# Order and split of one pair slot in a fused vision tower with routed experts: kbd, norms, routing, projection

### What is the reference?

```python
h = tok(x)                          # shifted patches and wavelet patches, layer norm, matmul
h = h + attn(layernorm(h))          # windows of 3 tokens at 4 scales, gelu, summed, projected
h = h + ffn(layernorm(h))

# ffn: T = 49 tokens of one image, D = 192, 12 heads of 16, 8 experts, HID = 768, top 2
xn = layernorm(x)                   # a norm of an already normed row
q, k, v = xn @ qkv_w.T + qkv_b
o = softmax(q @ k.T * 16 ** -0.5) @ v
x = x + (o @ proj_w.T + proj_b)
xn2 = layernorm(x)
logits = xn2 @ w_gate
top_vals, top_idx = top_k(logits, 2)
gates = softmax(top_vals)
for each expert e: out += gate[e] * (gelu(xn2 @ W1[e] + b1[e]) @ W2[e] + b2[e])
return x + out
```

### What does the change do?

All of it is in the slot functions of `Heads`, with two values of `const` and one of `acc` to match:

- PE raises a new semaphore, a_kk, after q and k; then comes the projection of lag 3, and v behind it. DVE's kbd waits for a_kk, ACT's qT and vbd still for a_qkv, after v.
- DVE reads the statistics of pair t right after the logits, and aggregates them right behind the subtraction of lag 2. The token norm stands directly behind kbd. Then come the residual (with a new wait for the c_r of the pair before), the one-hots, the second statistics, the sum, the second aggregate, and only then reciprocal and `on`.
- The scaling of the second norm goes from DVE to ACT, behind the exponential, as x times scale plus bias. For the bias POOL computes one more column, minus mean times reciprocal root (`st[:, 9:10]`), behind one more drain, ahead of c_r.
- Routing: the two one-hots are one instruction. C_EI is now -1 on partitions without a token, so the mask is not multiplied. `acc` starts with C_ER in its first partition, so the first row of an area is already in the ranks and its addition goes; the final count subtracts it. The exponential of the gates takes both top values itself (scale -1, bias), at the end of ACT's slot, and `m8` has two buffers.

```diff
 (gpsimd, lag 3)
-                g.tensor_tensor(st[:, 8:9], st[:, 8:9], mhalf, ALU.pow).then_inc(self.c_r, 1)
+                g.tensor_tensor(st[:, 8:9], st[:, 8:9], mhalf, ALU.pow)
+                pool.drain()
+                g.tensor_scalar(st[:, 9:10], st[:, 6:7], st[:, 8:9], -1.0, ALU.mult, ALU.mult).then_inc(self.c_r, 1)
...
 (clear)
         put(self.acc[:], 0.0)
+        g.tensor_copy(self.acc[0:1], self.const[0:1, C_ER:C_ER + E])
+        pool.drain()
...
 (vector)
             if n6 is not None:
+                m8 = self.m8[:, item(6)[1]]
+                if not isinstance(n6, int) or n6 > 1:
+                    dve.wait_ge(self.d_eg, n6 - 1)
                 dve.wait_ge(self.d_lg, n6 + 1)
                 v.tensor_copy(lg[:], pe1[:, 3, 256:256 + E]).then_inc(self.d_lgo, 1)
+            if n0 is not None:
+                v.bn_stats(self.bn[:, 0], row(hall, n0))
             dve.drain()
...
             if n0 is not None:
-                v.bn_stats(self.bn[:, 0], row(hall, n0))
-            if n4 is not None:
-                dve.wait_ge(self.c_r, n4 + 1)
-                dve.wait_ge(self.d_src, n4)
-                v.tensor_scalar(xn, row(x2, n4), st[:, 6:7], st[:, 8:9], ALU.subtract, ALU.mult).then_inc(self.c_x, 1)
-            dve.drain()
+                v.bn_aggr(st[:, 0:2], self.bn[:, 0]).then_inc(self.a_var, 1)
             if n6 is not None:
-                v.max_index(self.i8[:], self.m8[:], lg[:])
-                dve.wait_ge(self.d_eg, n6)
-                v.tensor_tensor(st[:, 12:13], self.m8[:, 1:2], self.m8[:, 0:1], ALU.subtract)
-            if n0 is not None:
-                v.bn_aggr(st[:, 0:2], self.bn[:, 0]).then_inc(self.a_var, 1)
+                v.max_index(self.i8[:], m8, lg[:])
             dve.drain()
...
             if n1 is not None:
-                dve.wait_ge(self.a_qkv, n1 + 1)
+                dve.wait_ge(self.a_kk, n1 + 1)
...
-            dve.drain()
-            if n6 is not None:
-                for k in range(2):
-                    v.tensor_scalar(self.oh[:, k], const[:, C_EI:C_EI + E], self.idx[:, k:k + 1], const[:, C_VAL:C_VAL + 1],
-                                    ALU.is_equal, ALU.mult)
-                dve.drain()
-                v.tensor_tensor(self.ohs[:], self.oh[:, 0], self.oh[:, 1], ALU.add).then_inc(self.d_oh, 1)
...
             if n3 is not None:
+                dve.wait_ge(self.c_r, n3)
                 dve.wait_ge(self.c_proj, n3 + 1)
                 v.tensor_tensor(row(x2, n3), row(x2, n3), pe1[:, 2, 256:256 + D], ALU.add)
-                dve.drain()
+            dve.drain()
+            if n6 is not None:
+                v.tensor_tensor(self.oh[:], const[:, C_EI:C_EI + E].unsqueeze(1).to_broadcast([P, 2, E]),
+                                self.idx[:].unsqueeze(2).to_broadcast([P, 2, E]), ALU.is_equal)
+            if n3 is not None:
                 v.bn_stats(self.bn[:, 1], row(x2, n3))
+            dve.drain()
+            if n6 is not None:
+                v.tensor_tensor(self.ohs[:], self.oh[:, 0], self.oh[:, 1], ALU.add).then_inc(self.d_oh, 1)
+            if n3 is not None:
+                v.bn_aggr(st[:, 6:8], self.bn[:, 1]).then_inc(self.c_var, 1)
...
-            if n3 is not None:
-                v.bn_aggr(st[:, 6:8], self.bn[:, 1]).then_inc(self.c_var, 1)
...
-                v.tensor_tensor(t[:, 0], self.pt1[:, 1, 0:E], const[:, C_ER:C_ER + E], ALU.add)
+                v.tensor_tensor(t[:, 1:3], self.oh[:], self.pt1[:, 1:2, 0:E].to_broadcast([P, 2, E]), ALU.mult)
                 v.tensor_tensor(self.acc[:], self.acc[:], self.ohs[:], ALU.add)
-                dve.drain()
-                v.tensor_tensor(t[:, 1:3], self.oh[:], t[:, 0:1].to_broadcast([P, 2, E]), ALU.mult)
...
 (scalar, behind the exponential of lag 2)
+            if n4 is not None:
+                act.wait_ge(self.d_src, n4)
+                act.wait_ge(self.c_r, n4 + 1)
+                f(self.xn[:, item(4)[1]], self.x2[:, bass.ds(n4, 1), :].rearrange("p o d -> p (o d)"), ACT.Identity,
+                  bias=self.st[:, 9:10], scale=self.st[:, 8:9]).then_inc(self.c_x, 1)
...
-            if n6 is not None:
-                act.wait_ge(self.d_oh, n6 + 1)
-                f(self.egs[:, bass.ds(n6, 1)], self.st[:, 12:13], ACT.Exp).then_inc(self.d_eg, 1)
...
 (scalar, end of the slot)
+            if n6 is not None:
+                act.wait_ge(self.d_oh, n6 + 1)
+                m8 = self.m8[:, item(6)[1]]
+                f(self.egs[:, bass.ds(n6, 1)], m8[:, 0:1], ACT.Exp, bias=m8[:, 1:2], scale=-1.0).then_inc(self.d_eg, 1)
...
 (tensor)
-                            mm(pp[0:H2, g, m * P:(m + 1) * P], self.wqk[:, h, g * D + m * H2:g * D + (m + 1) * H2],
-                               self.xT2[:, h], start=(h == 0), stop=(h == 1))
+                            last = mm(pp[0:H2, g, m * P:(m + 1) * P], self.wqk[:, h, g * D + m * H2:g * D + (m + 1) * H2],
+                                      self.xT2[:, h], start=(h == 0), stop=(h == 1))
+                last.then_inc(self.a_kk, 1)
+            if n3 is not None:
+                pe.wait_ge(self.c_out, n3 + 1)
+                mm(pe1[:, 2, 256:256 + D], self.onT[:, 0], self.wproj[:, 0], start=True, stop=False)
+                mm(pe1[:, 2, 256:256 + D], self.onT[:, 1], self.wproj[:, 1], start=False, stop=True).then_inc(self.c_proj, 1)
+            if n1 is not None:
                 for h in range(2):
                     last = mm(pp[:, 0, 256:256 + D], self.xT2[:, h], self.wqk[:, h, 2 * D:3 * D], start=(h == 0), stop=(h == 1))
                 last.then_inc(self.a_qkv, 1)
```

More of the change, by code:

```diff
@@ L400, in __init__ @@
         self.lg = sb("lg", [P, E])
-        self.m8 = sb("m8", [P, E])
+        self.m8 = sb("m8", [P, 2, E])
         self.i8 = sb("i8", [P, E], U32)
@@ L428, in __init__ @@
         self.a_var, self.a_r, self.a_x, self.a_xh, self.a_T, self.a_xT = sem("a_var"), sem("a_r"), sem("a_x"), sem("a_xh"), sem("a_T"), sem("a_xT")
-        self.a_qkv, self.a_q, self.a_v, self.a_k, self.b_s, self.b_sub = sem("a_qkv"), sem("a_q"), sem("a_v"), sem("a_k"), sem("b_s"), sem("b_sub")
+        self.a_kk, self.a_qkv, self.a_q, self.a_v, self.a_k, self.b_s, self.b_sub = sem("a_kk"), sem("a_qkv"), sem("a_q"), sem("a_v"), sem("a_k"), sem("b_s"), sem("b_sub")
         self.b_ex, self.b_pT, self.b_pTo, self.b_pv, self.b_on = sem("b_ex"), sem("b_pT"), sem("b_pTo"), sem("b_pv"), sem("b_on")
@@ L603, in slot @@
         def slot(item):
-            n0, n1, n2, n3, n4, n6 = (item(lag) and item(lag)[0] for lag in (0, 1, 2, 3, 4, 6))
-            if n4 is not None:
-                xn = self.xn[:, item(4)[1]]
+            n0, n1, n2, n3, n6 = (item(lag) and item(lag)[0] for lag in (0, 1, 2, 3, 6))
             lg = self.lg
@@ L618, in slot @@
             if n6 is not None:
-                v.max(self.m8[:], lg[:])
+                v.max(m8, lg[:])
             dve.drain()
@@ L698, in vector @@
         js, ers = const[:, C_J:C_J + NT], const[:, C_ER:C_ER + E]
-        v.tensor_copy(cnt, pe1[:, 3, 0:E])
+        v.tensor_tensor(cnt, pe1[:, 3, 0:E], ers, ALU.subtract)
         dve.drain()
@@ L781, in slot @@
         def slot(item):
-            n0, n1, n2, n3, n5, n6 = (item(lag) and item(lag)[0] for lag in (0, 1, 2, 3, 5, 6))
+            n0, n1, n2, n3, n4, n5, n6 = (item(lag) and item(lag)[0] for lag in (0, 1, 2, 3, 4, 5, 6))
             if n3 is not None:
@@ L909, in slot @@
                 last.then_inc(self.c_nT, 1)
-            if n3 is not None:
-                pe.wait_ge(self.c_out, n3 + 1)
-                mm(pe1[:, 2, 256:256 + D], self.onT[:, 0], self.wproj[:, 0], start=True, stop=False)
-                mm(pe1[:, 2, 256:256 + D], self.onT[:, 1], self.wproj[:, 1], start=False, stop=True).then_inc(self.c_proj, 1)
             if n2 is not None:
@@ L1781, in lay_out @@
     c[:, C_EPS:C_EPS + 2] = EPS
-    c[:, C_EI:C_EI + E] = np.arange(E)
     real = (p % B) < T
+    c[:, C_EI:C_EI + E] = np.where(real[:, None], np.arange(E)[None], -1)
     c[:, C_VAL] = real
```

### What does the profiler show before the change?

One profiled execution on the slowest core, in us unless ns is written; L12 is line 12 of the kernel. 1 busy time (PEld: TensorE's weight loads), 2 busy tenths in 40 slices (PEclk: granted clock), 3 DMA queues, 4 the chain that ended last, 5 costly groups with the idle time before them and its releaser, 6 DMA issues.

```text
span 1174.5 us, 24133 instructions
## 1 busy us (share of the span) xinstructions
PE 1012.2 (86%) x6992; PEld 868.3 (74%) x6993; DVE 668.7 (57%) x1777; ACT 457.7 (39%) x1140; POOL 553.2 (47%) x1061
## 2 busy tenths in 40 slices
PE   6969999999997987699998988888529999999960
PEld 4858898899875654487777777777429999999960
DVE  5465576485545788556777777777632222222216
ACT  1233233324113444434555555555213443444424
POOL 1485677586521222314566666666513334443330
PEclk9989999999998999799888898889659999999995
DMA  9447552561101500205400000000011111111119
GB/s 350 167 176 304 221 234 102 220 270 64 38 11 37 85 1 1 56 2 213 150 16 15 15 15 15 13 13 19 24 52 30 44 42 44 34 44 44 44 33 255
DMA packets 41702, 103.10 MB, mean 88 GB/s; under 512 B 7046, under 2 KB 28656, under 8 KB 38837
## 3 DMA queue, kind: packets, MB, share of 16 engines
q1 hardware_dynamic: 30085, 88.86, 21.9%
q0 software_dynamic: 5760, 9.68, 2.4%
q10 hardware_dynamic: 5808, 3.96, 1.1%
HBM read 86.30 MB, written 18.32 MB: 89 GB/s over the span
## 4 chain that ended last, share of the span: by engine, by line
PE 33%; issue 22%; POOLq 19%; DVE 9%; POOL 8%; DMA 4%; ACT 2%; DVEq 2%; SPq 1%; ACTq 0%
PE pe L1612 15%; POOLq L559 6%; PE pe L1621 4%; POOLq L537 3%; POOLq L526 2%; POOL xs_d L529 2%; DMA x<-yy_d 2%; POOL hall L540 1%; POOLq L510 1%; POOLq L549 1%; POOL xn L532 1%; DVE sc L316 1%; PE pe L183 1%; PE pe L184 1%; PE pp L895 1%
## 5 line engine op out<-in xcount | busy, mean ns | idle before, releaser
L1612 PE MATMUL pe<-wm,xm 128*128 128x193 f32 x1008 | 174.3, 332 | 1.5 <-DVEq L1416 1.5
L1612 PEld LDWEIGHTS pe<-wm,xm 128*128 128x128 f32 x1008 | 168.5, 193 | 5.8 <-issue 4.0
L841 ACT ACTIVATE hT<-pe,eb 128x128 f32<-128x128 f32 x336 | 92.7, 375 | 147.5 <-PE pe L965 147.5
L978 PE MATMUL pp<-w2s,hT 128*128 x672 | 118.5, 326 | 0.0
L978 PEld LDWEIGHTS pp<-w2s,hT 128*128 128x128 f32 x672 | 107.9, 190 | 0.2
L962 PE MATMUL pe<-xsT,ew 128*128 128x128 f32 x672 | 90.0, 285 | 3.5 <-ACT xsT L831 3.5
L762 DVE TENSOR_TENSOR ys<-pp,b2s 128x192 f32<-128x192 f32 x56 | 20.0, 358 | 123.4 <-PE pp L978 123.4
L962 PEld LDWEIGHTS pe<-xsT,ew 128*128 128x128 f32 x672 | 81.6, 196 | 8.8 <-ACT xsT L831 4.1
L529 POOL DMA_INDIRECT xs_d<-xsrc,dst x64 | 65.7, 1027 | 39.7 <-issue 39.7
L555 POOL DMA_INDIRECT yy_d<-ys,yix x56 | 57.2, 1021 | 46.4 <-issue 46.4
L895 PE MATMUL pp<-xT,wqk 128*96 128x128 f32 x512 | 76.8, 315 | 0.9 <-ACT xT L808 0.9
(11 more groups left out here) (267 smaller groups left out, 2229.9 us busy)
## 6 DMA issues: line engine op xcount, KB each, us to landing
xm<-in_xm SPq DMA_DIRECT2D x7, 2688.0 KB, 15.8
raw<-in_xwa SPq DMA_DIRECT2D x7, 1792.0 KB, 7.4
raw<-in_xwb SPq DMA_DIRECT2D x7, 1536.0 KB, 10.8
x<-in_x SPq DMA_DIRECT2D x4, 1536.0 KB, 8.6
xs<-xs_d SPq DMA_DIRECT2D x56, 96.5 KB, 1.9
x<-yy_d SPq DMA_DIRECT2D x8, 672.0 KB
w1s<-in_W SPq DMA_DIRECT2D x1, 4608.0 KB, 15.2
w2s<-in_W SPq DMA_DIRECT2D x1, 4608.0 KB, 25.3
```

Source lines behind the costliest of these rows:

```text
L841: last = f(self.hT[:, u, c], pe1[:, 2 * u + c % 2, (c // 2) * ROWS:(c // 2 + 1) * ROWS], ACT.Gelu, bias=self.b1[:, u, c:c + 1])
L978: last = mm(pp[:, u, 0:D], self.hT[:, u, n], self.w2s[:, bass.ds(e, 1), n * D:(n + 1) * D].rearrange("p o d -> p (o d)"), start=(n == 0), ...
L1612: mm(y[:, 0:D + 1], cell(q, c), wm[:, q, c], start=(q + c == 0), stop=(q == 3 and c == KC - 1))
```

### How long did it take before?

| | |
|---|---|
| time, median of 3 runs (lowest to highest) | 1175.44 us (1174.78 to 1179.16) |
| profiled execution: time, span | 1176.3 us, 1174.5 us |
| PE busy | 1012.2 us, 86% |
| PE weight loads busy | 868.3 us, 74% |
| DVE busy | 668.7 us, 57% |
| POOL busy | 553.2 us, 47% |
| ACT busy | 457.7 us, 39% |
| mean granted TensorE clock | 0.907 of full |
| share of the chain that ended last: PE, issue, POOL's sequencer | 33%, 22%, 19% |

### Did it help?

The kernel now needs 1.2% less time.

| | before | after |
|---|---|---|
| time, median | 1175.11 us (1174.38 to 1179.16, 4 runs) | 1161.61 us (1160.26 to 1164.37, 4 runs) |
| ratio after / before | | 0.988 (95% interval 0.986 to 0.990) |
| profiled execution: time, span | 1176.3, 1174.5 | 1160.92, 1159.1 |
| granted clock, whole span | 0.907 | 0.924 |

The kernel is 13.5 us faster in the medians, 15.4 in the two profiled spans. Where the 15.4 come from, by the starts of POOL's L507 and of the expert stage's first transposes: 10.4 in the 24 full slots (243.75 to 233.37 us), 3.0 in the seven slots before them (69.14 to 66.12), 0.2 behind them. The rest, 1.8, lies ahead of the slots (1.6: the first L507 starts at 495.60 before and 493.97 after) and among the experts, in code that the change hardly touches.

What follows compares the result with a forecast made beforehand. Two wait rings, through POOL and PE, bound the slot; cutting both leaves POOL's queue: 9.20 + 0.34 + 0.08 = 9.62 us. 24 × (10.16 − 9.62) = 13.0, plus 2: 15 off 1176.3, less 0.9: 1160.4 us, range 1153 to 1169.5.

Steps and rivals of the forecast that it cites:

- POOL's ring: Slot loop: wait ring L538, L630, L637, L507 through POOL and DVE closes at 9.9 us, 0.7 of it outside POOL.
- Step 3: DVE: first norm's statistics and aggregate earlier; ready about 8.4 us into POOL's slot, ahead of the 9.5 when wanted.
- 4: Second norm's scaling from DVE to ACT: 0.45 us, in 1.43 us of ACT idle; covered on both sides, costing nothing.
- the PE ring: Slot loop: v, kbd, one-hots, token norm, xh, transposes L938, next scores; 9.97 us a slot, cut to 8.9.
- Steps 1 and 2: PE and DVE: kbd starts about 0.75 us sooner, token norm directly behind kbd; the PE ring loses 1.05 us.
- Step 7: DVE's new wait for c_r ahead of L662, before the residual: c_r can't be late in a full slot.
- Step 6: POOL's new drain and TENSOR_SCALAR: 0.34 us a slot, bounds 0.33 and 0.69.
- rival A: POOL pays 0.69 us for the new instruction, or waits as much for ACT's scaling: period 9.97, 1169 us; chance 0.12.
- The allowance of 0.08 a slot for the clock: Full slots: added to POOL's 9.54 us for slots where the clock holds the PE ring above that, giving 9.62.
- Fill and tail: Slots before and behind the full ones: two without a scatter give 1 us each, 2; the last seven 0.
- B: TensorE: new idle drops the mean clock to 0.75, PE ring reaches 9.9 to 10.0 us; 1170 us, chance 0.10.
- C: TensorE: clock falls to 0.70, ring 10.4, with onT's wait 10.7 us; 12 us slower, 1188; chance 0.06.

Runs made afterwards that it cites:

- e1: Changed kernel with the second norm's scaling and first norm's statistics and aggregate back in old DVE order, without the new POOL instruction: 1168.2 us.
- e2: Changed kernel with kbd waiting for v again, projection at its old place and token norm behind the one-hots: 1161.68 us.
- e4: Changed kernel with the stream's residual sum moved from POOL to the end of DVE's slot: 1150.88 us.
- e5: e4 with kbd waiting for v, projection at its old place and token norm behind the one-hots: 1157.61 us.
- e7: e4 with only the token norm back behind the one-hots: 1151.69 us.
- e3: Changed kernel without POOL's new drain and TENSOR_SCALAR, leaving out the second norm's mean (incomplete result): 1149.37 us.
- e9: Changed kernel with POOL's new step, drain and TENSOR_SCALAR, done twice: 1173.4 us.
- e8: e4 with the two products of POOL's first norm made one TENSOR_SCALAR: 1150.21 us.
- e6b: e4 with only the projection back behind the transposes of lag 5, repeated with more rounds: 1151.12 us.
- e4b: e4 repeated with more rounds, residual sum on DVE in the changed kernel: 1149.08 us.
- e10: Changed kernel with a second drain right behind the new one on POOL: 1163.95 us.
- e6: e4 with only the projection back behind the transposes of lag 5, first comparison: 1155.78 us.

### Why was the prediction right, and where it was not?

- The bound. POOL's ring, closed through L538, the scaling, the aggregate and L507, was read rightly. e1 leaves it in place and gets 9.93 us with L507 waiting; the forecast of that ring was 9.9. The 1.02 us of each wait in the prediction include the 3.73 ahead of the first full slot; inside the 24 slots it was 0.91.
- Step 3 and 4, which open that ring, carry the result: e2 has them alone and the whole gain. "Shortening one ring alone would give little" failed. I followed the PE ring in one slot of 9.97 us and took it for the ring of every slot. That slot ran at half clock from 672 to 675, through scores and q/k. In e2, with the old PE order, most slots fit under POOL's 9.68; behind the first three the longest are two of 9.97 us. The excess over POOL's own 9.9 in the earlier trace rows was 0.2 us a slot, and that much, with the shorter routing, is what e1 takes off.
- Steps 1 and 2. The 1.05 us less of PE ring were not needed at 9.72. They count from there down: about 7 us between e4 and e5, of which the norm's place holds 2.6 to 2.9 by e7. kbd did not start at the end of q and k, as step 1 had it, in most slots: only 7 of 24 kbd waited for them. In the slot shown q and k take 1.91 us, at full clock, and end at 705.03; DVE is busy with the score maximum, the subtraction and what stands behind them from 703.57 and reaches kbd at 705.62. In the slot of the earlier trace rows, at half clock, q and k took 2.91 us and DVE waited. That the row order would let the norm wait for a_r in nearly every slot came out, 24 of 24.
- Step 4's cover held: c_x held up no POOL instruction in the waits. Step 7, the new wait for c_r, does not occur among them.
- Step 6, mis-sized. I priced the new step at 0.34 us from L511; it takes 0.50 by the rows and 0.51 by e3. The instruction is 0.26, not 0.19, the idle ahead of it 0.17 and 0.26 in turn, not 0.14, and the sum behind it lost its overlap with the power. The bounds, 0.33 and 0.69, hold it. That is nearly half of the way to rival A's price. The period, 9.72 for 9.62, is 0.10 over, which is why 24 slots gave 10.4 us for 13.0.
- The allowance of 0.08 a slot for the clock was too much: the mean lies 0.04 above the median (9.72, 9.68), and most of that is the first slot at 10.42, not the clock.
- Fill and tail: 2 forecast, 3.0 and 0.2 measured. The two slots ahead of the full ones gave 2.1, as forecast (10.07 and 10.03 us before, 9.38 and 8.65 after); most of the rest is the second slot (11.83 to 10.99), for which I had nothing.
- The clock. B and C feared a fall by more idle; it rose from 0.85 to 0.94, above the 0.80 to 0.87 that I expected. The order that I leaned on, idle and then the fall, is in the trace (before: 1.68 us of idle up to 791.75, a clock of 0.50 from 793 to 797). What went with the rise is that PE's wait for xh fell from 25.8 to 11.3 us; the last section has the same pair in the other kernels. That it is the cause was not tested. The new wait for onT came, in 16 of 24 slots, 0.8 us each (longest 1.6), as B had it. It did not lengthen the period, in which L507 waits for nobody.
- The sum: 15 us forecast for the profiled pair, 15.4 measured, but 1.8 of these lie outside the slots. Inside them it is 13.6. Against the medians 1160.4 stands beside 1161.6. Some of the closeness is luck: 2.6 too much in the full slots was made good by 1.2 in the others and by scatter.

### What carries over to other kernels?

When waits form rings through several engines, test each ring by undoing its cut alone: one slot of a trace shows how long a ring was then, not which ring sets the period, and a ring that depends on the clock must be read at both clock levels. Before adding even a one-column instruction, look whose queue is next: here it went to the engine that became the bound, and took back 12 us of what the change had freed. Then move off that queue whatever another engine has room for, as the 0.54 us sum went to DVE for another 11 to 12.5 us.

### What did the hardware show that I had not expected?

- POOL's drain ahead of L538, behind the scatter, is not constant. Behind the two scatters of a slot in the middle it leaves 0.8 to 1.1 us of idle, before and after the change. In the first full slots, at the end of the load of the expert weights (issued at 539 to 543, landed about 25 us later) and right behind it, it was longer: 1.32 us in the changed kernel, 2.43 and 2.58 in e2, 2.74 and 2.52 in e9. The second of e2:

```profile
576.14 0.98 POOL L529 DMA_INDIRECT xs_d<-xsrc,dst  x1 [0.30 <-issue]
...
577.66 0.22 POOL L536 TENSOR_TENSOR st<-st,const 128x1 f32<-128x1 f32 x1
580.46 0.57 POOL L538 TENSOR_TENSOR st<-st,const 128x1 f32<-128x1 f32 x1 [2.58 <-issue]
```

  Busy times of e2 by slot, of which the last two columns are DMA share and GB/s:

```profile
550.83:559.10 8.27, 7.62 (x79) 6.68 (x78) 6.71 (x25) 5.89 (x17) 4.59 (x12) 1.00 1.02 412
559.10:570.59 11.49, 10.75 (x87) 8.78 (x86) 7.79 (x29) 6.24 (x18) 6.82 (x15) 0.85 0.73 263
570.59:581.97 11.38, 9.99 (x72) 8.19 (x71) 6.45 (x23) 5.58 (x18) 6.75 (x17) 0.70 0.05 15
```

  It costs 0.7 us in the changed kernel and 3.5 in e2; before the change the first full slot shows nothing of it (0.81 us of idle, 10.21 us). That the load is the cause is not shown. e2's second stall stands in a slot with a DMA share of 0.05. e4, whose two first scatters start at 566.2 and 567.8, beside e8's at 565.7 and 567.2, loses 0.2 us where e8 loses 2.1. And near the end of the slots e2 has one more, with a DMA share under 0.1 around it:

```profile
827.43 0.57 POOL L538 TENSOR_TENSOR st<-st,const 128x1 f32<-128x1 f32 x1 [1.85 <-issue]
```

  A load placed otherwise was not tried.
- Kernels with the same work draw different clocks: 0.98 over 220 us in e4, 0.89 in e6b with one piece of PE's order moved. PE's busy share is 89% in e4b (197.13 of 220.29 us), 88% in the changed kernel (206.24 of 233.37, at 0.94) and 89% in the kernel before (217.67 of 243.80, at 0.85), so the share of a whole stretch does not tell its clock. What went with it over the full slots is the total of one wait, PE's for xh ahead of L938: 25.8 us at 0.85 before, 18.8 at 0.88 in e2, 15.6 to 17.4 at 0.90 in e1, e5 and e9, 11.3 and 12.5 at 0.94 after and in e10, 3.6 to 4.1 at 0.96 to 0.98 in e3, e4 and e7. e6 (15.8 at 0.94), e6b (13.2 at 0.89) and e8 (2.6 at 0.95) lie beside that line. The wait for onT, in the middle of PE's slot, does not go with it: e7 has the most of it at a clock of 0.97, beside little of the other.

```profile
PE pe L905 <- ACT onT L785: 20.3, 20, 1.7
...
PE pt L945 <- ACT xh L806: 3.6, 12, 0.4
```

  Nor does the length of the longest wait tell the clock, 1.7 us here and 1.2 in e1 at 0.90. Which of the two, the wait for xh or the low clock, brings the other about was not tested.
